# x loaded ahead of ctx, x0 to x3 quantised first, all quantised rows transposed by DMA

## The edit

All of x is issued first, in five pieces, then the mask row of batch 0 (added to x0 to x3 on GpSimd in place of the first accumulating DMA), then ctx with the gate weights among it. The statistics of six x tiles go to ScalarE. The x scale is found first and the ctx scale second. Each unit now holds two tiles of one tensor, x0 and x1 first; values are scaled in place in `z_sb` and `ctx_sb`, and `magic` has four slots in place of two. Every quantised row goes through the DMA transpose, and the TensorE transposes and ScalarE copies of x0 to x2 are gone. The gate's power of two is made by integer operations in place of a square root, and one of the four `wlo` parts is left with GpSimd in place of two.

```diff
+    MS = 4
+    X_PIECES = ((0, 2), (2, 4), (4, 8), (8, 12), (12, 16))
+    GATE_PIECES = ((0, 4), (4, 8), (8, 10))
+    MASK_ROWS = 1
+    assert TB == KT == TC == 4 and NT == 16 and GF == 9
...
-        FIRST_UNITS = [(("w", 0), ("w", 1)), (("w", 2), ("w", 3)), (("x", 0),), (("x", 1), ("x", 2)),
-                       (("x", 3), ("w", 4)), (("x", 4), ("w", 5)), (("w", 6), ("w", 7))]
...
+        UNITS = [("x", 0, 2), ("w", 0, 2), ("w", 2, 2), ("x", 2, 2), ("w", 4, 2), ("w", 6, 2), ("x", 4, 2),
+                 ("w", 8, 2), ("x", 6, 2), ("w", 10, 2), ("x", 8, 2), ("x", 10, 2),
+                 ("w", 12, 2), ("x", 12, 2), ("w", 14, 2), ("x", 14, 2)]
+        NFIRST = 7
+        W2_UNIT = 2
+        DVE_SHIFTS = [{0: 0, 1: 2, 2: 2, 3: 0}.get(u, 1) for u in range(len(UNITS))]
+        POOL_SHIFTS = [n - d for (_, _, n), d in zip(UNITS, DVE_SHIFTS)]
...
-        PE_QX = 3
...
-        POOL_Z = (2, 3, 6, 7, 8, 9, 10, 11, 12, 13)
-        POOL_GATES = 2
+        POOL_Z = (2, 3, 6, 7, 10, 11, 14, 15)
+        ACT_STATS = (8, 9, 10, 11, 12, 13)
+        POOL_GATES = 1
...
-            def load_x(c):
-                sp.dma_start(x_sb[:, c * TC:(c + 1) * TC, :], x_rows[:, c * TC:(c + 1) * TC, :]).then_inc(x_in[c], 16)
+            def load_x(i):
+                lo, hi = X_PIECES[i]
+                sp.dma_start(x_sb[:, lo:hi, :], x_rows[:, lo:hi, :]).then_inc(x_in[i], 16)
...
+            for i in range(len(X_PIECES)):
+                load_x(i)
+            sp.dma_start(mask_sb[:, :, :], mask[0:MASK_ROWS, :, :].rearrange("b o s -> o b s").to_broadcast(
...
+                [P, MASK_ROWS, D])).then_inc(mask_loaded, 16)
+            for c in range(NCH - 1):
                 load_ctx(c)
             load_gate(0)
             load_ctx(NCH - 1)
-            load_x(NCH - 1)
             load_gate(1)
-            sp.dma_start(gate_sb[0:GR, GF, :], gate_w[GF * P:G, :]).then_inc(gate_loaded[2], 16)
+            sp.wait_ge(tail_zeroed, 1)
+            load_gate(2)
...
+            def transpose_qx(u):
+                _, first, n = UNITS[u]
+                sp.wait_ge(quant_pool, u + 1)
+                for t in range(first, first + n):
+                    if t >= TB:
+                        sp.wait_ge(prod_done, t - TB + 1)
+                    sp.dma_start_transpose(qxT[:, t % TB, :, :], qx[:, t % TB, :]).then_inc(qx_landed[t % TB], 16)
...
-            def quantise(unit, k, slot, x_slot, between=lambda: None, step=None):
...
+            def source(u, lo, hi):
+                kind, t, _ = UNITS[u]
+                return (ctx_sb if kind == "w" else z_sb)[:, t + lo:t + hi, :]
+            def shift(u):
+                lo, hi = DVE_SHIFTS[u], UNITS[u][2]
+                pool.wait_ge(magic_done, u + 1)
+                pool.tensor_tensor(source(u, lo, hi), source(u, lo, hi), magic[:, u % MS, lo:hi, :],
+                                   ALU.add).then_inc(shifted_pool, 1)
+            def quantise(u, lo=0, hi=None):
+                kind, t, n = UNITS[u]
+                hi = hi or n
+                dst = qw[:, t + lo:t + hi, :] if kind == "w" else qx[:, t % 4 + lo:t % 4 + hi, :]
+                if lo < DVE_SHIFTS[u]:
+                    pool.wait_ge(shifted_dve, dve_shifts(u))
+                if hi > DVE_SHIFTS[u]:
+                    pool.wait_ge(shifted_pool, pool_shifts(u))
+                pool.tensor_tensor(dst, source(u, lo, hi), magic[:, u % MS, lo:hi, :], ALU.subtract).then_inc(quant_pool, 1)
...
+            def add_mask_row(t):
+                pool.tensor_tensor(x_sb[:, t, :], x_sb[:, t, :], mask_sb[:, t // TB, :], ALU.add).then_inc(xm_done, 1)
...
+            add_epsilon(0, 4)
+            coefficients(0, 1, 1)
+            layernorm(0)
+            add_epsilon(4, 8)
+            coefficients(1, 2, 2)
+            layernorm(1)
+            pool.wait_ge(mask_loaded, 16)
+            normalised(0)
+            for t in range(0, 3):
+                add_mask_row(t)
+            add_epsilon(8, 12)
+            pool.wait_ge(means_done, 4)
+            coefficients(2, 3, 2)
+            layernorm(2)
+            add_mask_row(3)
+            add_epsilon(12, 14)
+            add_epsilon(14, 16)
+            pool.wait_ge(means_done, 6)
+            coefficients(3, 5, 3)
+            layernorm(3)
+            shift(0)
+            quantise(0)
+            quantise(1)
+            quantise(2, 0, 1)
+            shift(3)
+            quantise(3)
+            normalised(3)
+            add_mask(1)
+            coefficients2(0, 0)
             gate_rest(0)
-            quantise_first(3)
-            coefficients2(0, 0)
-            gate_rest(1)
+            shift(4)
+            quantise(4)
+            coefficients2(1, 1)
+            shift(5)
+            quantise(5)
+            add_mask(2)
+            coefficients2(2, 0)
             add_mask(3)
...
+            shift(6)
+            wait_landed(6)
+            quantise(6)
...
+            def values(kind, t, n):
+                src, s, done = (ctx_sb, 1, wval_done) if kind == "w" else (z_sb, 0, xval_done)
+                act.activation(src[:, t:t + n, :], src[:, t:t + n, :], ACT.Copy, scale=qscale[:, s:s + 1]).then_inc(done, n)
...
+            def means(lo, hi, piece):
+                act.wait_ge(x_in[piece], 16)
+                for t in range(lo, hi):
+                    act.activation(qw[:, TB + ACT_STATS.index(t), :], x_sb[:, t, :], ACT.Copy, scale=-1.0 / D,
+                                   accum_out=small[:, 1, t:t + 1]).then_inc(means_done, 1)
+            def deviations(lo, hi):
+                for t in range(lo, hi):
+                    act.wait_ge(means_done, sum(u <= t for u in ACT_STATS))
+                    act.activation(qw[:, TB + len(ACT_STATS) + ACT_STATS.index(t), :], x_sb[:, t, :], ACT.Square, bias=small[:, 1, t:t + 1],
+                                   accum_out=squares[:, t:t + 1]).then_inc(squares_done, 1)
...
+            act.wait_ge(scales_done, 2)
+            values("w", 0, 2)
+            gate_squares(2)
+            values("w", 2, 2)
+            act.wait_ge(gss_done, 3)
             act.wait_ge(gscale_done, 1)
...
+            gate_leading(0)
+            gate_leading(1)
+            gate_copy(0)
+            values("w", 4, 2)
             gate_leading(2)
...
             layernorm2(0, 0, 0)
+            gate_leading_last()
             leading(0, 0)
-            first_values(5)
+            values("w", 6, 2)
             act.wait_ge(gb_loaded, 16)
             act.wait_ge(bias_scale_done, 1)
-            act.activation(gb[:, :], gb[:, :], ACT.Copy, scale=gam[:, 4:5]).then_inc(bias_set, 1)
+            act.activation(gb[:, :], gb[:, :], ACT.Copy, scale=gam[:, 2:3]).then_inc(bias_set, 1)
+            values("x", 4, 2)
...
+            statistics(range(0, 4))
+            statistics(range(4, 8))
+            z_max(0, range(0, 4))
+            statistics(range(14, 16))
+            z_max(1, range(4, 8))
             ctx_max(0)
-            z_max(0)
-            statistics(1, ((),) * TC)
             ctx_max(1)
-            statistics(2, ((),) * TC)
+            z_max(2, range(8, 12))
+            z_max(3, range(12, 16))
+            x_scale[0]()
             ctx_max(2)
-            z_max(1)
+            for x_step in x_scale[1:]:
+                x_step()
             ctx_max(3)
-            ctx_scale = scale_steps(1, 1)
             ctx_scale[0]()
+            exponents(0)
             ctx_scale[1]()
...
+            ctx_scale[2]()
+            magics(0)
+            ctx_scale[3]()
+            ctx_scale[4]()
+            dve.wait_ge(amax_floor, 2)
             dve.tensor_scalar(deq[:, :], amax[:, 0:1], 1.0 / E4M3_MAX ** 2, amax[:, 1:2],
                               ALU.mult, ALU.mult).then_inc(deq_done, 1)
...
+            exponents(1)
+            magics(1)
+            shifts(1)
+            gate_scale[0]()
+            exponents(2)
+            gate_scale[1]()
+            magics(2)
+            gate_scale[2]()
+            gate_scale[3]()
+            gate_scale[4]()
+            shifts(2)
+            gate_scale[5]()
+            dve.wait_ge(shifted_dve, dve_shifts(W2_UNIT))
+            dve.tensor_tensor(qw[:, 3, :], ctx_sb[:, 3, :], magic[:, W2_UNIT, 1, :], ALU.subtract).then_inc(w3_done, 1)
+            exponents(3)
+            magics(3)
+            gate_rest(1)
...
+                pe.wait_ge(qx_landed[slot], qx_landings(n))
+                if n % TB == 0:
+                    pe.wait_ge(quant_pool, unit_of("w", n + TB - 1) + 1)
+                if n == 0:
+                    pe.wait_ge(w3_done, 1)
...
+            spread_maxima(0, prod[:, 0:P], (pmax_done, 1), spread_T)
+            for i, (_, hi) in enumerate(GATE_PIECES):
+                pe.wait_ge(gate_loaded[i], 32 if hi > GF else 16)
+                gate_transposes(0, i)
+                gate_transposes(1, i)
+            spread_maxima(1, prod[:, P:2 * P], (pmax_done, 2), spread_T)
             spread_maxima(2, trans[:, 0:P], (gspread_done, 1), gspread_T)
...
```

(174 more changed lines are left out.)

318 lines of the change are left out of this document (90 added, 228 removed).

## The program it belongs to

```python
def xattn(input, weight, bias):          # input: layernorm(x), weight: ctx, bias: mask
    x_dq = fp8_quant_dequant(input)      # one amax over the whole tensor, e4m3
    w_dq = fp8_quant_dequant(weight)     # one amax over the whole tensor
    return jnp.einsum('bmk,bkn->bmn', x_dq, w_dq) + bias

def ffn(x, gate_w, gate_b, vector_pool): # gate_w: 1251 x 512, vector_pool: 1250 x 33 x 512
    scores = jnp.einsum('bsh,vh->bsv', x, gate_w) + gate_b
    max_idx = jnp.argmax(scores, axis=-1)
    replacement = vector_pool[jnp.minimum(max_idx, 1249), 16]
    return jnp.where((max_idx == 1250)[..., None], x, replacement)

x = x + xattn(layernorm(x), ctx, mask)   # x, ctx: 4 x 512 x 512 f32; mask: 4 x 1 x 512
x = x + ffn(layernorm(x), gate_w, gate_b, vector_pool)
```

## The kernel as it stood

| what | us |
|---|---|
| time, median of 3 | 199.78 |
| the profiled execution, its time | 200.72 |
| its span | 198.9 |
| PE busy | 140.5 (71%) |
| DVE busy | 162.2 (82%) |
| POOL busy | 134.2 (67%) |
| ACT busy | 63.2 (32%) |

### Profiler output for the unedited kernel

The page is one execution under the profiler, slowest core; times in us unless marked ns, Lnnn a source line. Parts: engine busy times, 40 slices in busy tenths (PEclk is TensorE's granted clock), DMA queues, the critical chain, the costliest instruction groups (busy, mean ns, idle before and its releaser), DMA issues.

```text
span 198.9 us, 2235 instructions
## 1 busy us (share of the span) xinstructions
PE 140.5 (71%) x759; PEld 80.2 (40%) x759; DVE 162.2 (82%) x264; ACT 63.2 (32%) x83; POOL 134.2 (67%) x165
## 2 busy tenths in 40 slices
PE   0000001626558859999999999999999999999900
PEld 0000001615124354555646646646546556555500
DVE  1499999999966949999999999999999594673551
ACT  2111416887536071313513513414302222021000
POOL 2414694989184968989898898998997626334440
PEclk9999999967655969999999999999999999999995
DMA  6999999999004920112422413413323521133033
GB/s 219 325 397 386 387 388 296 194 207 166 1 0 71 158 38 0 52 27 63 124 61 73 131 31 107 115 43 108 86 73 107 122 92 53 53 105 109 21 137 105
DMA packets 18601, 26.02 MB, mean 131 GB/s; under 512 B 7867, under 2 KB 8123, under 8 KB 18590
## 3 DMA queue, kind: packets, MB, share of 16 engines
q1 hardware_dynamic: 15198, 17.49, 26.4%
q0 software_dynamic: 3392, 8.39, 19.6%
HBM read 19.98 MB, written 4.19 MB: 122 GB/s over the span
## 4 chain that ended last, share of the span: by engine, by line
PE 54%; DVE 25%; DMA 6%; POOL 5%; ACT 5%; issue 3%; SPq 0%; DVEq 0%; POOLq 0%
PE scores L879 15%; PE scores L880 14%; PE scores L881 14%; PE prod L866 6%; DMA ctx_sb<-in_ctx 4%; PE trans L872 4%; DVE cmax L729 4%; DVE stats L720 3%; DVE cmax L644 3%; DVE magic L597 3%; DVE magic L589 3%; DMA z<-in_L_ffn_vector_pool,pool_row 2%; DVE z2lo L634 2%; DVE idx L825 2%; DVE val L604 1%
## 5 line engine op out<-in xcount | busy, mean ns | idle before, releaser
L879 PE MATMUL scores<-whi,z2lo 128*128 128x512 f16 (+1 forms) x192 | 66.4, 346 | 0.7 <-DVE z2lo L634 0.7
L880 PE MATMUL scores<-wlo,z2hi 128*128 128x512 f16 (+1 forms) x192 | 66.1, 344 | 0.0
L881 PE MATMUL scores<-whi,z2hi 128*128 128x512 f16 (+1 forms) x192 | 66.1, 344 | 0.0
L433 POOL DMA_INDIRECT z<-in_L_ffn_vector_pool,pool_row x16 | 19.4, 1211 | 21.3 <-DVE pool_row L827 19.8
L497 ACT ACTIVATE z<-x_sb,small 128x512 f32<-128x512 f32 x16 | 13.0, 814 | 54.0 <-POOL x_sb L440 41.7
L879 PEld LDWEIGHTS scores<-whi,z2lo 128*128 128x128 f16 x192 | 19.0, 99 | 17.6 <-DVE z2lo L634 1.7
L881 PEld LDWEIGHTS scores<-whi,z2hi 128*128 128x128 f16 x192 | 19.0, 99 | 15.8 <-issue 0.5
L894 PE MATMUL prod<-ident,spread 128*128 128x128 f32 x2 | 0.9, 462 | 34.5 <-DVE spread L656 34.5
L880 PEld LDWEIGHTS scores<-wlo,z2hi 128*128 128x128 f16 x192 | 19.1, 99 | 15.4 <-issue 0.3
L634 DVE SCALAR_TENSOR_TENSOR z2lo<-trans,z2hi 128x512 f16<-128x512 f32 x16 | 10.8, 678 | 15.4 <-ACT z2hi L502 15.3
L825 DVE FIND_INDEX8 idx<-top,sums 128x8 uint32<-128x1251 f32 x16 | 23.3, 1455 | 0.0
(11 more groups left out here) (80 smaller groups left out, 213.5 us busy)
## 6 DMA issues: line engine op xcount, KB each, us to landing
ctx_sb<-in_ctx SPq DMA_DIRECT2D x4, 1024.0 KB, 13.6
x_sb<-in_mask_Bx1xS_ff POOLq DMA_DIRECT2D x4, 1024.0 KB, 15.2
out<-x_sb SPq DMA_DIRECT2D x15, 256.0 KB, 2.0
x_sb<-in_x SPq DMA_DIRECT2D x3, 1024.0 KB, 14.8
gate_sb<-in_L_ffn_gate_w SPq DMA_DIRECT2D x1, 1280.0 KB, 15.3
x_sb<-in_x SPq DMA_DIRECT2D x2, 512.0 KB, 3.7
gate_sb<-in_L_ffn_gate_w SPq DMA_DIRECT2D x1, 1024.0 KB, 14.4
gb<-in_L_ffn_gate_b SPq DMA_DIRECT2D x1, 625.5 KB, 13.5
```

Source lines behind the costliest of these rows:

```text
L433: pool.indirect_dma_start(out=z2[:, j, :], out_offset=None, in_=pool_rows, in_offset=bass.IndirectOffsetOnAxis(ap=pool_row[:, j:j + 1], ax ...
L879: pe.matmul(dst, z2lo[:, par, k, :], whi[:, k, lo:hi], start=k == 0, stop=False)
L880: pe.matmul(dst, z2hi[:, par, k, :], wlo[:, k, lo:hi], start=False, stop=False)
L881: last = pe.matmul(dst, z2hi[:, par, k, :], whi[:, k, lo:hi], start=False, stop=k == KT - 1)
```

## Measured

Run time went up by 3.4%.

The kernel became slower: 207.26 us, the median of four runs (206.64 to 211.13), against 199.62 us before in the same runs; the ratio is 1.034 with a 95% interval of 1.0299 to 1.0382. Some executions of a kernel fall in a slower state (here the one of 211.13 us; the other three have a median of 206.85 us), and the ratios, and the differences of medians between variants, leave them out. The profiled execution has a span of 205.9 us, 7.0 us over the 198.9 us of before.

A forecast was written before the change was run, and what follows sets the result against it. TensorE bounds the steps, so only the scores' start and early-step losses count, with GpSimd the chain after the scales: 199.8 - 4.3 (earlier first score) - 2 (early steps) = 193.5 us, range 189.0 to 198.5 us.

The forecast's parts named there:

- The way to the other side: Early steps: GpSimd queue and three late mask DMAs delay coefficients and transposes of x2 to x5; 8 us stall, 201.5 us; slower 0.12.
- The sum that gave 193.5 us: Whole kernel: 199.8 us less 4.3 us for an earlier first score and 2 us from the early steps.
- the clock only for the first score: Start of the scores: TensorE begins at half its clock before and after the change, which moves nothing.
- the prologue's gain of 4.3 us: Before the scores: earlier scales and the GpSimd chain bring the first score from 62.80 to about 58.5 us.
- eleven tile operations: Prologue on GpSimd: shifts and quantising of x0 to x3, w0 to w2, 1.26 us each, some 13.9 us, ending about 51.7 us.
- The steps behind the stall kept their pace: Steps, 90 to 190 us: TensorE sets the pace, busy 98.84 of 100 us; the change leaves those matmuls alone.
- The 2 us from tiles 1 and 2 being ready sooner: Early steps: tile 1 ready sooner behind tile 0, as ScalarE has no copies left; gives back about 2 us.
- Moving the transposes of x0 to x2 to DMA: Prologue: TensorE's transposes of x0 to x2 leave a chain that no longer binds; no size given.

## Review

### Why the prediction was wrong

The kernel took 207.26 us where 193.5 us (189.0 to 198.5) and a faster kernel were forecast.

**The main cause: bytes of the late mask DMAs ahead of a transpose on the critical path.** The mask of batches 1 to 3 is added to x by DMAs that accumulate. The change moved those of batches 2 and 3, 1 MB each, to 69.9 and 73.2 us (before, those of batches 0 to 2 went out from 27.3 us on and that of batch 3 at 60.6 us). That is just ahead of the DMA transposes of x4 and x5. x4's transpose took 8.5 us in place of 2.5 us, and TensorE stood idle for 5.93 us in front of product 4, that of x4. With the three mask DMAs issued from 29 us on and nothing else altered, the transposes of x4 and x5 took 2.5 us and the kernel 197.48 us, 1.2% (0.6 to 1.8%) faster than the one before. With the late DMAs left in place but cut to 16 of 512 columns, the same packets and 2 MB fewer, it took 199.48 us. So it is the bytes, and with them placed elsewhere the change as a whole gains, though 1.2% and not the 3% forecast.

**The forecast named this and priced it as a side case.** The way to the other side was that late masks delay the transposes of x2 to x5, that the first steps stall for 8 us, and that the kernel takes 201.5 us; the forecast gave slower a chance of 0.12. The sum that gave 193.5 us has no term for this delay: it was put at nothing. The stall came, in 5.93 us where 8 were named, and its worth was underrated in two ways. It was set against a prologue gain that did not come. And it was taken at its own length: TensorE came back from it at half clock, so that product 4 took 1.87 us where 0.86 us is usual, and eight score matmuls 0.43 us each where 0.22 us is usual, some 1.0 + 1.7 = 2.7 us more. 193.5 us plus 4.9 us at the first score (the next step), 5.9 us of stall and 2.7 us of half clock is 207.0 us, so these terms carry the whole miss. The forecast had looked at the clock only for the first score, where it is at half either way.

That a mask DMA slows a transpose was there to be read before the change. The kernel before issued the mask DMA of batch 3 at 60.59 us and the transpose of x3 at 65.71 us, which took 5.4 us where later ones take 2.4; nothing waited for it. From the view of the tile `qxT`, 64 to 68 us:

```profile
L302 SPq DMA_TRANSPOSE qxT<-qx x1: 1267/1267/1267, 65.7 to 65.7; - x1
...
DMA to landing us min/median/max: 5.4/5.4/5.4
```

The Trainium skill, "DMA: Bandwidth & Descriptors", section "Queues, rings and completion order", says that each DMA engine takes its queue rows in turn, one packet at a time. That two rows slow each other down agrees with 2.5 us against 8.5 us here; the turns themselves are not seen in these traces.

**The step of the sum that failed: the prologue's gain of 4.3 us.** The scales came as forecast, the x scale at 33.85 us (forecast 33.5) and the ctx scale at 37.81 us (38). GpSimd was then to run eleven tile operations back to back and end them at 51.7 us; it ended them at 55.77 us, and the first score started at 63.41 us, not at 58.5 us. GpSimd's own durations were priced well, 13.2 us in all against 13.9. But in this stretch it waited 4.6 us for VectorE (1.62, 1.93 and 1.09 us) and so ended 4.1 us late; the other 0.8 us of the 4.9 us came behind it, on the way from the coefficients to the first score. VectorE's operations had no term in the sum. Four of its operations on the rounding constants, up to that of x2 and x3, took 1.21, 2.23, 2.08 and 1.64 us where 0.68, 0.42, 0.42 and 0.68 us are usual: 5.0 us more, on a chain on which GpSimd waits for VectorE. They ended 0.3 to 0.6 us behind the GpSimd operation that was running. With GpSimd's work on x0 and x1 cut to 16 of 512 columns the first two of these took 0.69 and 0.43 us, the third and the fourth, beside full GpSimd operations, still 2.08 and 1.64 us, and the first score came 1.9 us earlier. What the last two cost is read from the trace and was not tested. This too was there to be read before the change: the trace of the kernel before has the same bf16 operation on half the width (128x512) at 2.54 us, at 47.39 us, while GpSimd makes its part of `wlo` from 47.03 to 49.78 us:

```profile
47.39 2.54 DVE L597 TENSOR_SCALAR magic<-magic 128x512 bf16<-128x512 bf16 x1
```

```profile
47.03 2.75 POOL L337 TENSOR_TENSOR wlo<-sums,whi 128x1251 f16<-128x1251 f32 x1
```

The Trainium skill, "SBUF — State Buffer", section "SBUF: two separate sides", says that GpSimd and VectorE's two-port modes share one pair of ports, which whoever starts first holds for a whole instruction, so that the loser waits and does not share. By that rule a constant that starts behind GpSimd lasts until GpSimd's operation ends; the traces agree (ends at 42.73 after 42.44 and 47.03 after 46.74 us). The ports themselves are not seen in the traces.

**What held.** The steps behind the stall kept their pace, and the clock at the first score was half as before, though for twelve score matmuls in place of four. The 2 us from tiles 1 and 2 being ready sooner were there: step 1's scores were done at 81.52 us, and without the stall step 2 would have followed after one product, at about 82.4 us in place of 83.78. Their reason is only in part the one forecast, that ScalarE has no copies left to make. What the trace of the kernel before shows is TensorE waiting 2.54 us for tile 1, and the chain of that wait goes back through tile 1's coefficients on GpSimd (from 68.47 us) to three quantising operations there (64.54 to 68.37 us); after the change these coefficients were made from 64.76 to 66.54 us and the wait was gone. So the size was met in part by luck.

```profile
71.62 1.11 PE L872 MATMUL trans<-ident,z 128*128 128x128 f32 x4 [2.54 <-ACT z L497]
```

Moving the transposes of x0 to x2 to DMA cost nothing that shows in the changed kernel: those of x0 and x1 landed in 2.5 us, that of x2 in 9.6 us beside the mask DMA of batch 1, at about 65.4 us, still ahead of product 2 at 68.49 us. It is not free in every order: with the mask DMAs issued from 29 us on, x0's took 8.0 us and product 0 started 0.8 us later.

### What to carry to other kernels

A DMA that nobody waits for soon is not free where it stands: put the large accumulating ones where no small transfer on the critical path follows within their traffic, and price a small transfer beside them at several times its quiet latency (8.5 to 9.6 for 2.5 us here). Before counting on a chain of GpSimd and VectorE operations, look in the trace for VectorE's 16-bit operations beside GpSimd's, and price them up to the end of the GpSimd operation. A stall of TensorE can cost more than its length: here eight score matmuls and a product at half clock came behind it.

### What the runs showed of the hardware

- A DMA transpose of one 128x512 bf16 tile landed in 2.5 us in a quiet stretch and in 8.5 us with two 1 MB accumulating DMAs issued 5 and 9 us ahead of it, and in 9.6 us with one issued just ahead of it. With the same number of packets and 2 MB fewer the former was back to 2.5 us.
- VectorE's 128x1024 bf16 operation took 0.42 us alone and up to 2.23 us when it started while a GpSimd tile operation ran, ending 0.3 us behind it, while its operation with one operand in PSUM kept its 0.74 us beside one.
- After 5.93 us of idle time TensorE's granted clock was at the lower of its two levels: 0.43 us for a score matmul in place of 0.22 us, for eight of them.
